# The experts' second layer in earlier slots of an LSTM loop, with two accumulation banks in place of one

## Chip, cores, metric

One core of one Trainium2 chip. The metric is device time in microseconds, median of the runs. The engines are named as in the profile: PE (TensorE matmul) and PEld (its weight load), DVE (VectorE), ACT (ScalarE), POOL (GpSimd), SP (SyncE, which issues the DMAs).

## The reference, cut to what matters

Four residual layers run one after the other on `x` of shape (4, 256, 128): four sequences (B) of 256 steps, 128 features.

```
x = x + attention(x)   # 16 heads, keys at t-1, t, t+1 and one conditional key
x = x + rnn(x)         # h = tanh(xw_t + h @ Wh), 256 steps
x = x + lstm(x)        # gates = xW_t + h @ Wh, 256 steps
x = x + moe(x)         # below
# moe: for e in 4 experts:  y_e = gelu(x @ ew1[e] + eb1[e]) @ ew2[e] + eb2[e]
#      out = sum_e w_be[:, e] * mask[e] * y_e  (top 2 of 4 by a gate on means over all steps)
#      plus a shared expert: gelu(x @ sw1 + sb1) @ sw2 + sb2
```

`ew1` and `sw1` are 128x512, `ew2` and `sw2` are 512x128. The gate needs the mean of the LSTM's output over all steps, so the five networks' outputs are kept and weighted at the end.

## The kernel before, in words

Everything lies in SBUF with the features on the 128 partitions and (step, sequence) along the free axis. The steps are cut into 8 chunks of 32 steps, 128 columns each. A software pipeline written out by hand runs iterations -2 to 8. In iteration i the LSTM does the 32 steps of chunk i; the RNN does 32 steps, 22 ahead of the LSTM; the attention works on chunk i + 2; the five networks ("experts" 0 to 3 and the shared one, 4) work on chunk i - 1. Iterations 0 to 7 have the LSTM, 1 to 7 the experts beside it, and iterations 6 and 7 have no attention left. Iterations 2 to 4 are one hardware loop. Iteration 8 does the experts of the last chunk alone, from a list of its own (`ALONE`).

An iteration has 32 **slots**, one LSTM step each. Each engine has its own program, and all go through the slots in the same order, with semaphores between them. In a slot PE issues, in this order: the LSTM's 12 small matmuls (lines 573, 577; eight on `h_hi`, four on `h_lo`), the RNN's input in slots 10 and 26 (548, 550) and its 3 matmuls (590, 592), the attention's matmuls of that slot, the experts' units of that slot, and one gate of the LSTM's input in slots 11 to 14 and 28 to 31 (555, 557). PE takes its matmuls in that order, so what stands in slot s is ahead of the LSTM's matmuls of step s + 1. Those wait for `h_hi` (DVE, line 1084), the end of a chain that goes from PE's gates through ACT (756), DVE (1077, 1080), ACT (769) and DVE (1084). This chain carries the time of a step; what PE does beside it is free as long as it fits between.

The attention's matmuls are: keys and queries in slots 0 to 7 (481, 488), scores in slots 8 to 13 (503; two blocks each in 8 and 9, then one), the scores turned in slot 15 (513), the weights turned in slot 21 (520), the weights spread over the heads in slots 22 to 29 (535, f16, one block a slot; even blocks go to the queries' bank `q_bank`, odd ones to `h_bank`), and the output projection in slots 24 to 31 (541). DVE multiplies each spread block with the values (1046) in slots 22 to 29, POOL adds.

The experts' work is a list of 40 **units**, each one 128x128 by 128x128 f32 matmul (two MATMUL records in the trace): 20 of the first layer (`W1`, line 604, to `h_bank` and `y_bank` in turn, followed by a gelu on ACT, line 727) and 20 of the second (`W2`, line 616). Four W2 units accumulate one expert's output, which ACT then copies out with the bias (line 737) and counts in `y_ready`. `BESIDE_LSTM` (lines 137, 138) says how many units each slot takes: two of W1 in each of slots 0 to 9, none in 10 to 15, two of W2 in slots 16 to 19, one in each of slots 20 to 31. All five experts accumulate in `y_bank`, so the first unit of expert n waits until ACT has copied out expert n - 1. The last chunk's experts alternate between `k_bank` and `q_bank`.

PE's clock has two levels in the profile, 1.2 GHz (granted clock 0.50) and 2.4 GHz (1.00).

Of the kernel before, what the change touches and what calls it, by code (L numbers as in the profile page):

```python
# [46 lines left out]
CB = CH // P  # L47
STEPS = 32
CHUNK = STEPS * B
NCHUNK = T // STEPS  # L50
# [5 lines left out]
NET = 5  # L56
# [67 lines left out]
class Experts:  # L124
# [7 lines left out]
    def units(self, s):  # L132
# [2 lines left out]


BESIDE_LSTM = Experts([(layer, n) for layer in (W1, W2) for n in range(NET)],
                      [2] * 10 + [0] * 6 + [2] * 4 + [1] * 12)
ALONE = Experts([(W1, 0), (W1, 1), (W2, 0), (W1, 2), (W2, 1), (W1, 3), (W2, 2), (W1, 4), (W2, 3), (W2, 4)], [4] * 10)


# [17 lines left out]
def need(eng, semaphore, count):  # L159

    if not (isinstance(count, int) and count <= 0):
        eng.wait_ge(semaphore, count)


def program(nc, xT, cond_vecs, rows, wq, wk, wv, wo, w_rx, w_rh, w_lx, w_lh, gate_w, time_w, fw1, fw2,
            biases, bias_of, scales, identity, ones_head, spread, lower, out):
    with ExitStack() as ctx:
# [3 lines left out]
        def ps(name, shape):  # L171
            return ctx.enter_context(nc.psum_tensor(name, shape, F32))

        def sem(name):
            return ctx.enter_context(nc.semaphore(name))
# [74 lines left out]
        k_bank, q_bank = ps("k_bank", [P, 512]), ps("q_bank", [P, 512])  # L250
        h_bank, y_bank = ps("h_bank", [P, 512]), ps("y_bank", [P, 512])
# [36 lines left out]
        def spread_ps(c, cb):  # L288
            other = y_bank if early(c) else h_bank
            return (other if cb % 2 else q_bank)[:, 0:3 * CHUNK].rearrange("p (j t) -> p j t", j=3)  # L290
# [4 lines left out]
        def y_ps(c, n):  # L295

            if isinstance(c, int) and c == NCHUNK - 1:
                return (k_bank, q_bank)[n % 2][:, 0:CHUNK]
            return y_bank[:, 0:CHUNK]


        in_x, in_k, in_q, in_v, in_wo, in_rec, in_ffn, in_spread = (sem(n) for n in ("in_x", "in_k", "in_q", "in_v", "in_wo", "in_rec", "in_ffn", "in_spread"))
# [6 lines left out]
        k_done, q_done, k_ready, q_ready = (sem(n) for n in ("k_done", "q_done", "k_ready", "q_ready"))  # L309
# [14 lines left out]
        y_done, y_ready, base_ready = sem("y_done"), sem("y_ready"), sem("base_ready")  # L324
# [106 lines left out]
        def _(pe):  # L431
# [91 lines left out]
            def spread_weights(c, cb):  # L523

                if cb == 0:
                    pe.wait_ge(alpha_rows_ready, c + 1)
                    pe.wait_ge(q_ready, CB * c + CB)
                else:
                    need(pe, term_ready, CB * c + cb - 1)
                    if cb == 1 and not (isinstance(c, int) and c < NCHUNK and c <= 2):  # L530
                        pe.wait_ge(gel_ready, NET * HB * (c - 2))
                    if isinstance(c, int) and c == 0 and cb == 1:
                        pe.wait_ge(av_out_ready, 1)
                for j in range(3):
                    last = pe.matmul(spread_ps(c, cb)[:, j, :], spread_s[:, cb, j, :], alpha_rows[:], start=True,
                                     stop=True, skip_group_check=True)
                last.then_inc(spread_done, 1)
# [69 lines left out]
            def expert_out(c, n, hb):  # L607
                if hb == 0:
                    if isinstance(c, int) and c == NCHUNK - 1:
                        pe.wait_ge(y_ready, NET * c + max(n - 1, 0))  # L610
                    elif n == 0:
                        pe.wait_ge(gel_ready, NET * HB * (c + 1))
                    else:
                        pe.wait_ge(y_ready, NET * c + n)
                pe.wait_ge(gel_ready, NET * HB * c + HB * n + hb + 1)
                pe.matmul(y_ps(c, n), fw2_s[:, n, hb, :], gel[:, n % NHID, hb, :], start=(hb == 0),  # L616
                          stop=(hb == HB - 1)).then_inc(y_done, 1)
# [11 lines left out]
            def iteration(i, do_lstm, do_rec, do_attn, do_experts):  # L629
# [4 lines left out]
                for s in range(STEPS):  # L634
# [10 lines left out]
                    if do_attn:  # L645
                        if 0 <= s - key_slot < CB:
                            project_kq(i + 2, s - key_slot)
                        if next_block(i, s) is not None:
                            project_kq(1, next_block(i, s))
                        for cb in score_blocks(i, s, score_slot):  # L650
                            scores(i + 2, cb)
                        if isinstance(i, int) and i == -2 and s in prologue:
                            prologue[s]()
                        if s == keep_scores_slot(i, score_slot) + 1:
                            turn_scores(i + 2)
                        if isinstance(i, int) and i == 0 and s == MOD_SLOT + 1:
                            modulation()
                        if s == spread_slot - 1:
                            if isinstance(i, int) and i == -2:
                                pe.wait_ge(identity_ready, 1)  # L660
                                pe.wait_ge(spread_ready, 3)
                            turn_weights(i + 2)
                        if 0 <= s - spread_slot < CB:
                            spread_weights(i + 2, s - spread_slot)
                        if 0 <= s - out_slot < CB:
                            project_out(i + 2, s - out_slot)
                    if do_experts:
                        for layer, n, hb in experts.units(s):
                            (hidden if layer is W1 else expert_out)(i - 1, n, hb)
                        if last_one and s == LOGIT_SLOT:  # L670
                            gate_logits()
# [15 lines left out]
        def _(act):  # L687
# [41 lines left out]
            def expert_out(c, n):  # L729

                act.wait_ge(y_done, HB * (NET * c + n + 1))
                bias = vec[:, V_B2 + n:V_B2 + n + 1]
                if n < EXPERTS:
                    dst = y_all[:, n, :, bass.ds(STEPS * c, STEPS)]
                else:
                    dst = acc[:, :, bass.ds(STEPS * c, STEPS)]
                act.activation(dst.rearrange("p b t -> p t b"), by_step(y_ps(c, n)), ACT.Identity,  # L737
                               bias=bias).then_inc(y_ready, 1)
# [545 lines left out]
```

## Time and profile before

| | |
|---|---|
| median of 3 runs | 564.23 us (562.15, 564.23, 564.39) |
| profiled execution, its own time | 562.49 us |
| its span | 560.7 us |
| mean granted clock of PE | 0.612 |
| busy share: PE, DVE, ACT, POOL | 86%, 58%, 40%, 32% |

The span is the time from the first to the last instruction; 1.8 us of the execution's own time lie around it. Stretches of the trace below are cut where ACT starts line 756, so a stretch from slot a to slot b is the time of those steps. Slot 0 of iterations 0 to 7 starts at 83.03, 138.79, 195.77, 254.57, 311.77, 370.11, 428.07 and 480.95 us; the last step starts at 531.31 us. The durations of matmuls overlap: what one costs on PE is read from the start of it to the start of the next.

### The profile page before, as it was taken

The numbers are of one execution on the slowest core, as the hardware profiler recorded it, in microseconds if no ns is written. First come the engines' busy times: TensorE is split into PE (matmuls) and PEld (weight loads), VectorE is DVE, ScalarE is ACT, GpSimd is POOL, SyncE is SP. The second block draws the span as 40 slices with busy tenths as digits, with TensorE's granted clock in tenths as the row PEclk, the third lists the DMA queues.
The fourth block names the chain that finished last, engine by engine and source line by source line (L and its number), as shares of the span: only waits on it lengthen the run. The fifth ranks groups of instructions, "written<-read, shape, count | busy, mean of one in ns | idle before, by whom it ended". The sixth has DMA issues, their size and how long they took to land.

```text
span 560.7 us, 16534 instructions
## 1 busy us (share of the span) xinstructions
PE 479.6 (86%) x5723; PEld 411.3 (73%) x5723; DVE 323.7 (58%) x1749; ACT 225.7 (40%) x1319; POOL 180.3 (32%) x483
## 2 busy tenths in 40 slices
PE   5738699869989999999989999998999988978692
PEld 5437388558867997798779977897789766866582
DVE  2966136567656665676567555767565444444427
ACT  1302214322834364336433554355434533542342
POOL 0506664325342534152515261426143111100000
PEclk9858555555965577557855595569555555555558
DMA  7710000000000000000000000000000000000001
GB/s 231 205 38 1 1 1 2 2 2 2 2 3 1 2 4 2 3 2 1 0 0 0 0 0 0 0 2 3 1 2 3 1 3 1 1 4 1 0 1 38
DMA packets 8136, 7.90 MB, mean 14 GB/s; under 512 B 1831, under 2 KB 6572, under 8 KB 8076
## 3 DMA queue, kind: packets, MB, share of 16 engines
q1 hardware_dynamic: 8076, 7.13, 4.4%
q8 instruction: 34, 0.56, 0.4%
q14 instruction: 26, 0.21, 0.1%
HBM read 6.61 MB, written 0.52 MB: 13 GB/s over the span
## 4 chain that ended last, share of the span: by engine, by line
PE 60%; DVE 19%; ACT 10%; issue 6%; POOL 3%; DMA 1%; ACTq 0%; SPq 0%; DVEq 0%; POOLq 0%
PE gates_bank L573 11%; PE y_bank L616 9%; PE gates_bank L577 6%; PE h_bank L604 5%; PE k_bank L541 4%; DVE cell L1080 4%; ACT cell_bank L769 3%; PE k_bank L481 3%; DVE cell_prod L1077 3%; DVE h_hi L1084 3%; PE y_bank L604 3%; ACT cell L756 3%; PE gates_bank L557 3%; PE k_bank L503 3%; PE q_bank L488 2%
## 5 line engine op out<-in xcount | busy, mean ns | idle before, releaser
L573 PEld LDWEIGHTS gates_bank<-h_hi,wl_parts 128*128 128x128 f16 x2040 | 81.7, 106 | 75.1 <-DVE h_hi L1084 70.5
L573 PE MATMUL gates_bank<-h_hi,wl_parts 128*128 128x4 f16 x2040 | 95.3, 169 | 36.0 <-DVE h_hi L1084 34.8
L840 POOL TENSOR_TENSOR r_lo<-r_full,r_hi 128x4 f16<-128x4 f32 x256 | 51.6, 202 | 215.4 <-ACT r_full L745 213.3
L1077 DVE SCALAR_TENSOR_TENSOR cell_prod<-cell 128x8 f32<-128x8 f32 x256 | 45.1, 176 | 100.2 <-ACT cell L756 96.3
L756 ACT ACTIVATE cell<-gates_bank 128x16 f32<-128x16 f32 x256 | 47.3, 185 | 132.8 <-PE gates_bank L577 125.1
L616 PE MATMUL y_bank<-gel,fw_s 128*128 128x128 f32 x280 | 92.8, 456 | 0.9 <-ACT y_all L737 0.7
L769 ACT ACTIVATE cell_bank<-cell 128x4 f32<-128x4 f32 x256 | 45.4, 177 | 88.5 <-DVE cell L1080 88.5
L1084 DVE SCALAR_TENSOR_TENSOR h_hi<-cell,cell_bank 128x4 f16<-128x4 f32 x256 | 40.4, 158 | 63.5 <-ACT cell_bank L769 63.5
L800 POOL TENSOR_TENSOR prod<-q_s,kd_s 128x384 f32<-128x384 f32 x64 | 64.0, 1001 | 28.4 <-ACT q_s L697 14.7
L616 PEld LDWEIGHTS y_bank<-gel,fw_s 128*128 128x128 f32 x280 | 70.6, 324 | 2.2 <-ACT y_all L737 1.4
L577 PE MATMUL gates_bank<-h_lo,wl_parts 128*128 128x4 f16 x1020 | 66.3, 169 | 0.0
L1080 DVE SCALAR_TENSOR_TENSOR cell<-cell_prod 128x4 f32<-128x4 f32 x256 | 52.6, 206 | 8.7
L744 ACT ACTIVATE r_hi<-rec_bank 128x4 f16<-128x4 f32 x256 | 44.7, 175 | 26.2 <-PE rec_bank L592 23.1
L590 PE MATMUL rec_bank<-r_hi,wr_parts 128*128 128x4 f16 x510 | 50.0, 168 | 1.8 <-ACT r_full L745 1.6
L541 PE MATMUL k_bank<-att,wo_s 128*128 128x128 f32 x128 | 46.1, 461 | 1.3 <-POOL att L818 1.3
L604 PE MATMUL h_bank<-x,fw_s 128*128 128x128 f32 x160 | 45.4, 376 | 1.6 <-DVE x L1070 0.9
L1089 DVE TENSOR_TENSOR h_lo<-cell_bank,h_hi 128x4 f16<-128x4 f32 x256 | 41.5, 162 | 8.9
L577 PEld LDWEIGHTS gates_bank<-h_lo,wl_parts 128*128 128x128 f16 x1020 | 46.2, 105 | 0.1
L592 PE MATMUL rec_bank<-r_lo,wr_parts 128*128 128x4 f16 x255 | 42.5, 167 | 1.3 <-POOL r_lo L840 0.7
L745 ACT ACTIVATE r_full<-rec_bank 128x4 f32<-128x4 f32 x256 | 43.4, 169 | 0.0
L815 POOL TENSOR_TENSOR pair<-term 128x128 f32<-128x128 f32 x64 | 29.2, 456 | 41.5 <-DVE term L1046 31.7
L590 PEld LDWEIGHTS rec_bank<-r_hi,wr_parts 128*128 128x128 f16 x510 | 37.0, 109 | 5.3 <-ACT r_full L745 2.6
(199 smaller groups left out, 881.0 us busy)
## 6 DMA issues: line engine op xcount, KB each, us to landing
fw_s<-in_fw SPq DMA_DIRECT2D x10, 256.0 KB
x_in<-in_xT SPq DMA_DIRECT2D x1, 512.0 KB, 3.6
wk_s<-in_wk SPq DMA_DIRECT2D x1, 512.0 KB, 4.3
wv_s<-in_wv SPq DMA_DIRECT2D x1, 512.0 KB, 5.8
wq_s<-in_wq SPq DMA_DIRECT2D x1, 512.0 KB, 5.8
wo_s<-in_wo SPq DMA_DIRECT2D x1, 512.0 KB, 6.6
out_y<-acc SPq DMA_DIRECT2D x1, 448.0 KB, 3.2
spread_f<-in_spread SPq DMA_DIRECT2D x6, 64.0 KB, 4.3
```

The lines of the kernel that those rows point to most:

```text
L541: pe.matmul(proj_ps, wo_s[:, cb, :], att[:, cb % NATT, :], start=(cb == 0), stop=(cb == CB - 1)).then_inc(proj_done, 1)
L573: pe.matmul(gates_ps[half][:, gate, col, :], wl_parts[:, part, gate * P:(gate + 1) * P], h_hi[:], start=False, stop=False, skip_group_chec ...
L577: last = pe.matmul(gates_ps[half][:, gate, col, :], wl_parts[:, 0, gate * P:(gate + 1) * P], h_lo[:], start=False, stop=True, skip_group_c ...
L590: pe.matmul(dst, wr_parts[:, part, :], r_hi[:], start=False, stop=False, skip_group_check=True)
L604: pe.matmul(hid_ps[hb % 2], fw1_s[:, n, hb * P:(hb + 1) * P], x2[:, :, :], start=True, stop=True).then_inc(hid_done, 1)
L616: pe.matmul(y_ps(c, n), fw2_s[:, n, hb, :], gel[:, n % NHID, hb, :], start=(hb == 0), stop=(hb == HB - 1)).then_inc(y_done, 1)
L756: act.activation(cell[:, 0:4, :], gates_ps[s // HALF][:, :, s % HALF, :], ACT.Tanh, scale=lstm_back).then_inc(gates_ready, 1)
L769: act.activation(cell_tanh, cell[:, 4, :], ACT.Tanh, scale=0.5).then_inc(cell_tanh_ready, 1)
L800: pool.tensor_tensor(prod[:, cb % NPROD, :, :], repeat_mid(q_s[:, cb, :], 3), window(kd_s[:, cb, :]), ALU.mult).then_inc(prod_ready, 1)
L1077: dve.scalar_tensor_tensor(cell_prod[:], cell[:, 0:2, :], 1.0, cell[:, 3:5, :], ALU.add, ALU.mult).then_inc(cell_prod_ready, 1)
L1080: dve.scalar_tensor_tensor(cell[:, 4, :], cell_prod[:, 1, :], 0.5, cell_prod[:, 0, :], ALU.mult, ALU.add).then_inc(cell_ready, 1)
L1084: dve.scalar_tensor_tensor(h_hi[:], cell[:, 2, :], 1.0, cell_tanh, ALU.add, ALU.mult).then_inc(h_hi_ready, 1)
```

## The change

Of the experts' second layer, 4 units go to slots 10 and 11, 15 to slots 12 to 16 (three each) and the last to slot 17; slots 18 to 31 have none. Odd experts (1 and 3) accumulate in `q_bank`, even ones stay in `y_bank`. An expert's first unit now waits for the copy of the expert two before it. Expert 1's first unit waits as well until all queries of the iteration are out of `q_bank`, and the first spread block, which goes to `q_bank`, waits until expert 3 is out of it. The amount of work is the same; iteration 8 and its list are not touched.

```
 BESIDE_LSTM = Experts([(layer, n) for layer in (W1, W2) for n in range(NET)],
-                      [2] * 10 + [0] * 6 + [2] * 4 + [1] * 12)
+                      [2] * 10 + [2, 2] + [3] * 5 + [1] + [0] * 14)
...
-            return y_bank[:, 0:CHUNK]
+            return (y_bank, q_bank)[n % 2][:, 0:CHUNK]
...
                     pe.wait_ge(q_ready, CB * c + CB)
+                    if not (isinstance(c, int) and c <= 2):
+                        pe.wait_ge(y_ready, NET * (c - 2) - 1)
...
-                        pe.wait_ge(y_ready, NET * c + n)
+                        need(pe, y_ready, NET * c + n - 1)
+                        if n == 1 and not (isinstance(c, int) and c + 3 >= NCHUNK):
+                            pe.wait_ge(q_ready, CB * (c + 3) + CB)
```

## Rows read from the trace of the kernel before

**Rows 1.** Page, section 2: granted clock of PE in 40 equal slices.

```profile
PEclk9858555555965577557855595569555555555558
```

**Rows 2.** Iterations 3, 6, 7: us, busy (instructions) of PE, PEld, DVE, ACT, POOL; PEclk.

```profile
254.57:311.77 57.20, 53.59 (x709) 47.22 (x707) 36.14 (x200) 26.57 (x165) 22.65 (x60) 0.65 0.00 0
...
428.07:480.95 52.88, 46.48 (x587) 39.05 (x585) 24.74 (x164) 24.54 (x153) 7.61 (x36) 0.50 0.01 2
480.95:531.31 50.36, 41.42 (x489) 33.61 (x488) 23.14 (x157) 20.82 (x106) 2.65 (x13) 0.50 0.01 1
```

**Rows 3.** Busy time by stretch: slots 22 to 31 of iterations 0, 1 and 2.

```profile
121.09:138.79 17.70, 14.83 (x204) 12.77 (x200) 13.10 (x62) 4.95 (x41) 9.32 (x28) 0.50 0.01 3
...
177.00:195.77 18.77, 18.36 (x222) 17.08 (x220) 13.30 (x62) 6.22 (x43) 9.16 (x28) 0.50 0.01 1
235.69:254.57 18.88, 18.50 (x224) 17.29 (x222) 13.34 (x62) 6.45 (x43) 9.14 (x27) 0.50 0.01 1
```

**Rows 4.** Timeline of PE, slot 29 of iteration 3 (start, us, line, idle before).

```profile
305.60 0.40 PE L573 MATMUL gates_bank<-h_hi,wl_parts 128*128 128x4 f16 x8
...
306.32 0.74 PE L541 MATMUL k_bank<-att,wo_s 128*128 128x128 f32 x2
306.86 0.63 PE L616 MATMUL y_bank<-gel,fw_s 128*128 128x128 f32 x2
307.28 0.53 PE L557 MATMUL gates_bank<-x,wlx_s 128*128 128x64 f32 x2
307.60 0.40 PE L573 MATMUL gates_bank<-h_hi,wl_parts 128*128 128x4 f16 x8
```

**Rows 5.** Timeline of PE, end of slot 27 of iteration 0, which has no experts.

```profile
131.25 0.37 PE L573 MATMUL gates_bank<-h_hi,wl_parts 128*128 128x4 f16 x8 [0.42 <-DVE h_hi L1084]
```

**Rows 6.** Timeline of PE, slots 9 to 11 of iteration 3, at 2.4 GHz.

```profile
270.99 0.62 PE L503 MATMUL k_bank<-prod,ones_head_s 128*16 128x128 f32 x12
271.54 0.49 PE L604 MATMUL h_bank<-x,fw_s 128*128 128x128 f32 x2
271.87 0.39 PE L604 MATMUL y_bank<-x,fw_s 128*128 128x128 f32 x2
272.10 0.35 PE L573 MATMUL gates_bank<-h_hi,wl_parts 128*128 128x4 f16 x8
...
273.82 0.35 PE L573 MATMUL gates_bank<-h_hi,wl_parts 128*128 128x4 f16 x8 [0.26 <-DVE h_hi L1084]
...
274.36 0.41 PE L503 MATMUL k_bank<-prod,ones_head_s 128*16 128x128 f32 x6
275.02 0.28 PE L555 MATMUL gates_bank<-bias_of_s,bias_parts 68*128 68x256 bf16 x1 [0.26 <-DVE x L1060]
```

**Rows 7.** Timeline of PE, end of slot 12 of iteration 3, at 1.2 GHz.

```profile
276.81 0.69 PE L557 MATMUL gates_bank<-x,wlx_s 128*128 128x64 f32 x2
277.37 0.38 PE L573 MATMUL gates_bank<-h_hi,wl_parts 128*128 128x4 f16 x8
```

**Rows 8.** Timeline of PE, iteration 6: end of slot 7 (two units), then slot 12.

```profile
440.06 0.63 PE L604 MATMUL y_bank<-x,fw_s 128*128 128x128 f32 x2
440.65 0.37 PE L573 MATMUL gates_bank<-h_hi,wl_parts 128*128 128x4 f16 x8
...
447.86 0.67 PE L557 MATMUL gates_bank<-x,wlx_s 128*128 128x64 f32 x2
449.02 0.37 PE L573 MATMUL gates_bank<-h_hi,wl_parts 128*128 128x4 f16 x8 [0.49 <-DVE h_hi L1084]
```

**Rows 9.** Busy time by stretch: slots 10 and 11 of iteration 3, then slots 12 and 13.

```profile
272.67:275.79 3.12, 2.36 (x39) 1.59 (x40) 1.99 (x11) 1.00 (x9) 1.86 (x5) 1.00 0.00 0
275.79:279.60 3.81, 3.81 (x62) 2.87 (x62) 1.67 (x11) 1.02 (x9) 1.16 (x3) 0.50 0.00 0
```

**Rows 10.** Second-layer matmuls (page, section 5), and ACT's copy of an expert (line 737).

```profile
L616 PE MATMUL y_bank<-gel,fw_s 128*128 128x128 f32 x280 | 92.8, 456 | 0.9 <-ACT y_all L737 0.7
...
L737 ACT ACTIVATE y_all<-y_bank,vec x28: 463/483/491, 169.9 to 525.6; 128x128 f32<-128x128 f32 x16, 128x128 f32 x12
```

## The prediction

> **What bounds the kernel now.** I read the page first, then the timeline of PE slot by slot, then stretches cut at slot borders. The page gives PE 86% busy, but a step bound by its chain and a step bound by PE look alike there, so the limit has to be read per slot. On the timeline the test is the LSTM's first matmul (line 573): if its row shows idle time that `h_hi` ended, the chain set the step and PE had room; if the row before runs into it, PE set the step. In slot 12 of iteration 6 the chain sets it, with 0.49 us idle [rows 8]; in slot 29 of iteration 3 PE does, with no idle, and the step takes 307.60 - 305.60 = 2.00 us [rows 4]. A step that only its chain sets takes 52.88 / 32 = 1.65 us (iteration 6, nearly all of it such steps) [rows 2]. Iteration 3 takes 57.20 us, 4.3 more [rows 2], and these stand in two places: slots 0 to 3, where keys, queries and first-layer units meet, and slots 22 to 31, where the spread, the output projection, the LSTM's input and one second-layer unit meet. The change touches the second place and fills slots 10 to 17.
>
> PE's clock is the other thing to see. In the 40 slices it is near 5 tenths, with a rise once in each of iterations 1 to 5 and none in 6 and 7 [rows 1]; by stretches iteration 3 has 0.65, iterations 6 and 7 have 0.50, which is 1.2 GHz throughout [rows 2]. In iteration 3 it is at 2.4 GHz up to the end of slot 11 and at 1.2 GHz in slots 12 and 13 [rows 9].
>
> **What a unit costs.** At 1.2 GHz, from its start to the next matmul's, 307.28 - 306.86 = 0.42 us [rows 4]. At 2.4 GHz two units take 272.10 - 271.54 = 0.56 us, the second 0.23, the first 0.33 as it follows another kind of matmul [rows 6]; so three take 0.33 + 0.23 + 0.23 = 0.79.
>
> **Part 1: slots 18 to 31 lose 16 units in each of iterations 1 to 7.** The unit in slots 22 to 31 is on the path only where PE sets the step. Iteration 0 shows these slots with the same attention and no experts: 17.70 us, against 18.77 to 18.88 in iterations 1 to 5 (five rows) [rows 3]. So the gain is 18.84 - 17.70 = 1.14 us in each, 5.7 us in all, though ten units by 0.42 would be 4.2 in each: the rest lay under the chain, which DVE's multiplications lengthen here. In iteration 0 the step out of slot 27 waits 0.42 us for `h_hi` [rows 5], which is chain and stays. Bounds: 0.9 to 1.4 each, since the DVE work falls a little differently when PE is early. In iterations 6 and 7 there is no attention and the steps are chain-bound there: no gain. In slots 18 to 21 I count nothing, as the units there fit.
>
> **Part 2: slots 10 to 17 in iterations 1 to 5.** All depends on the clock. It fell after slots 10 and 11, which hold no expert unit: 39 matmuls in 3.12 us [rows 9]. In slots 0 to 9, with two units each, it stayed. The change puts two or three units into exactly the slots after which it fell, so I take it that 2.4 GHz lasts through slot 16. The Trainium skill, "TensorE: Matmul & The Clock Gate", Part 1, says that the throttled state is the default and that activity releases it; the rows agree in direction, and by that rule too the filled slots would keep the high level.
>
> At 2.4 GHz, slot 12 or 13 has: the LSTM and RNN matmuls 0.54 us (273.82 to 274.36 in slot 11), one score block 0.28 (half of 271.54 - 270.99) [rows 6], three units 0.79, one gate about 0.25 (0.56 at 1.2 GHz in slot 12 [rows 7], which includes the handover). Sum 1.86 against 1.65: 0.2 over, with bounds 0.05 and 0.3. Two slots in five iterations: 2.0 us. Slot 10 of iterations 2 to 4 has 0.26 idle and takes two units at 0.56 [rows 6], part of which the ends of the scores before hide: 0.1 each, 0.3 us in all. In slot 11 the units run in the 0.26 us in which PE waits for `x1` [rows 6] and the room after: nothing. Slots 14 to 17 hold one gate, the turned scores or nothing beside three units: they fit. Part 2 costs 2.3 us, bounds 0.5 to 3.5.
>
> **Part 3: slots 10 to 17 in iterations 6 and 7, at 1.2 GHz.** With two units alone a slot has 440.65 - 440.06 - 0.42 = 0.17 us left [rows 8], so a third costs 0.42 - 0.17 = 0.25: slots 15 and 16. In slots 12 to 14 a gate stands beside them. Alone, it starts at 447.86; its second matmul starts 0.67 - 0.42 = 0.25 later, against 0.11 in slot 29 (0.53 - 0.42) [rows 4, 8], so the change of kind costs 0.14 and the gate holds PE for 0.32 (307.60 - 307.28) + 0.14 = 0.46, to 448.32. The LSTM starts at 449.02: 0.70 free. Three units need 1.27, so each of the three slots is 0.57 over. With 0.3 for slots 10 and 11 (the RNN's input and the gates' bias beside two units; between 0 and 0.5) iteration 6 pays 3 x 0.57 + 2 x 0.25 + 0.3 = 2.5 us. In iteration 7 the RNN has ended by slot 10 and each slot has 0.08 more room: 2.0. Together 4.5 us, if the clock stays. It may rise there: these slots become as full as slots 0 and 1 of the other iterations, after which it rose. If it rises after slot 11 or 12, some 1.0 us is left. I take 3.7, nearer the upper end, as the rows show 0.50 in all of these iterations [rows 2].
>
> **Part 4: the banks and the waits.** PE's idle time before second-layer matmuls is 0.9 us in all 280, 0.7 of it for ACT's copy [rows 10]; that is all that a second bank can give in the old order. The Trainium skill, "Perfetto Trace Analysis", Optimizing Tensor Performance, wants independent groups rotated through banks so that copies overlap the next group; by that rule one would expect a gain, by the row it is at most 0.9 us. In the new order the second bank has a use: an expert starts in the slot in which the one before it ends, and a copy takes 0.48 us [rows 10], which PE would wait for. With the copy of the expert two before it, one to two slots earlier, there is no wait. The wait for the queries stands in slot 12, and they are copied out in slots 0 to 7; the wait before the first spread stands in slot 22, and expert 3 ends in slot 15. Expert 0 waits in slot 10 for the last gelu; its unit ends by 272.10 [rows 6], the gelu a copy's length later at most, about 272.7, and the units of slot 10 are not due before 272.10 + 0.54 + 0.28 = 272.92. All cost nothing; a late one would hold PE's whole queue, the next step first. On ACT the copies follow the units, five an iteration as before. No DMA is moved.
>
> **The sum.** -5.7 + 2.3 + 3.7 = +0.3 us, on an execution of 562.49 us: 562.8. That execution is near the low end; with the three runs the four known times average 563.4, so for a median I say 563.7. With this spread, a difference under 0.5% (2.8 us) can't be told from none.
>
> **Rivals.**
>
> *Faster: the dense slots are hidden.* The clock rises in iterations 6 and 7 too (1.0 us left of part 3), and slots 12 and 13 at 2.4 GHz are at their low bound (0.5 us). Then -5.7 + 0.5 + 1.0 = -4.2: 559.2. For it: the clock rose after slots no fuller than these. Against: iterations 6 and 7 ran two units a slot for ten slots at 0.50. The Trainium skill's rule on activity, named above, speaks for this one.
>
> *Slower: the high clock does not hold.* Place: slots 12 to 16 of iterations 1 to 5. At 1.2 GHz slot 12 has no room left (276.81 runs into 277.37) [rows 7], so three units cost some 1.2 us there and in slot 13, 0.57 in slot 14, about 0.6 in slot 15 and 0.25 in slot 16: 3.8 an iteration, 3.4 more than at 2.4 GHz. It decides from the first iteration that loses the clock: one gives 567.1, all five +17, 580.7. Against it: it held in every slot with units. For it: it fell in each of the five iterations between slots 11 and 12, and emptier slots 26 to 31 may put off the rise in slots 0 to 3.
>
> *Slots 22 to 31 don't get shorter*, because DVE holds them: part 1 gives half, 566.5. Against: iteration 0 does the same DVE work in 17.70 us.
>
> **Chances.** Forecast (within 2.8 us of no change) 0.52; faster rival 0.22; clock lost in some iteration 0.21; the last 0.05, so slower 0.26. The range reaches down to the faster rival's upper half, 560.0, and up past the loss of one iteration's clock, 568.0; the likeliest case alone spans 561 to 566.
>
> **What would show it.** Right: slots 22 to 31 of iterations 1 to 5 at about 17.7 us; granted clock of iterations 1 to 5 higher than 0.65, at 1.00 through slot 16; slots 12 and 13 at about 1.85 us there; slots 12 to 14 of iterations 6 and 7 at about 2.2 us at 0.50; no idle of PE on `y_ready` or `q_ready`. Wrong: 0.50 in slots 12 to 16 of an early iteration, a clock that rises in 6 or 7, or slots 22 to 31 still near 18.8.

## The result and the profile after

The changed kernel takes 558.8 us (median of four runs, 558.47 to 559.77) against 564.1 for the kernel before (four runs, 562.15 to 564.39): ratio 0.9916, interval 0.9894 to 0.9937. That is 0.8% faster; the prediction was 563.7 us, no measurable change, with a range from 560.0, so the range missed too. On another chip the changed kernel gave 559.00 us, ratio 0.993 (0.9912 to 0.9948). The profiled execution is 558.47 us with a span of 556.7, against 562.49 and 560.7, and the mean granted clock is 0.675 against 0.612. The diff's new lines shift the line numbers: 555, 557, 573, 577, 590, 592 and 535 are 2 higher in the trace after, 616 is 620, 840 is 844, and the chain's lines in ACT and DVE are 4 higher.

The page of the changed kernel: busy share and count by engine, and the granted clock in 40 slices.

```profile
PE 437.6 (79%) x5723; PEld 379.1 (68%) x5723; DVE 319.7 (57%) x1749; ACT 225.6 (41%) x1319; POOL 180.8 (32%) x483
...
PEclk9957555555896579757965797579755575557567
```

Beside [rows 1] each of iterations 1 to 5 now has a longer high stretch, and iterations 6 and 7, which had none, each have a short one. By stretches of the changed kernel (iterations 3, 6, 7; the columns of [rows 2]):

```profile
251.94:308.00 56.06, 47.85 (x709) 42.09 (x707) 35.18 (x200) 26.75 (x164) 22.76 (x61) 0.74 0.00 0
421.41:476.23 54.82, 41.82 (x587) 37.00 (x585) 24.83 (x165) 24.59 (x153) 7.34 (x36) 0.56 0.01 2
476.23:528.43 52.20, 36.70 (x490) 32.10 (x488) 23.30 (x157) 21.25 (x108) 2.80 (x13) 0.57 0.01 1
```

Iteration 3 loses 1.14 us, iterations 6 and 7 grow by 1.94 and 1.84. The emptied slots 22 to 31 of iterations 0, 1 and 2 in the changed kernel, beside [rows 3]:

```profile
121.58:139.31 17.73, 14.85 (x204) 12.80 (x201) 13.12 (x62) 4.95 (x40) 9.28 (x28) 0.50 0.01 3
177.54:195.29 17.75, 14.92 (x204) 12.83 (x201) 13.15 (x62) 4.95 (x41) 9.64 (x29) 0.50 0.01 1
234.35:251.94 17.59, 15.22 (x204) 13.17 (x202) 12.53 (x62) 5.15 (x40) 9.59 (x29) 0.50 0.00 1
```

With experts and without, these slots now take nearly the same time. The filled slots of iteration 3, beside [rows 9] (changed kernel: slots 10 and 11, 12 and 13, 14 to 17):

```profile
270.24:273.85 3.61, 3.61 (x62) 3.05 (x65) 2.12 (x11) 1.49 (x11) 2.40 (x5) 1.00 0.00 0
273.85:277.30 3.45, 3.45 (x61) 3.00 (x60) 1.49 (x10) 1.50 (x10) 0.71 (x3) 1.00 0.00 0
277.30:283.76 6.46, 5.62 (x86) 4.84 (x84) 3.64 (x24) 3.62 (x22) 0.86 (x4) 1.00 0.00 0
```

The clock stays at 1.00 to the end of slot 17. Slots 12 and 13 take 1.73 us each. The middle cut of [rows 9], 275.79, is not where the step of slot 12 starts (276.29) but where the clock falls; cut at the starts of the steps, slots 10 and 11 of the kernel before took 3.62 us and slots 12 and 13 took 3.31. The timeline of PE in the changed kernel shows slot 13 term by term:

```profile
275.09 0.34 PE L575 MATMUL gates_bank<-h_hi,wl_parts 128*128 128x4 f16 x8
...
275.54 0.41 PE L503 MATMUL k_bank<-prod,ones_head_s 128*16 128x128 f32 x6
275.88 0.49 PE L620 MATMUL q_bank<-gel,fw_s 128*128 128x128 f32 x2
276.20 0.61 PE L620 MATMUL y_bank<-gel,fw_s 128*128 128x128 f32 x4
276.65 0.33 PE L559 MATMUL gates_bank<-x,wlx_s 128*128 128x64 f32 x2
276.82 0.34 PE L575 MATMUL gates_bank<-h_hi,wl_parts 128*128 128x4 f16 x8
```

From start to start: the LSTM and RNN 0.45, the score block 0.34, three units 0.77, the gate 0.17; in all 1.73, with no idle time. Beside [rows 7] and [rows 8], iteration 6 of the changed kernel by windows (slots 12 to 16):

```profile
441.79:443.98 2.19, 2.19 (x26) 2.19 (x24) 0.75 (x5) 0.50 (x4) 0.20 (x1) 0.50 0.01 4
443.98:446.17 2.19, 2.19 (x26) 2.19 (x24) 0.75 (x5) 0.90 (x6) 0.20 (x1) 0.50 0.00 0
446.17:448.17 2.00, 2.00 (x26) 2.00 (x25) 0.76 (x5) 0.97 (x5) 0.20 (x1) 0.66 0.00 0
448.17:449.80 1.63, 1.38 (x24) 1.19 (x23) 0.75 (x5) 0.98 (x5) 0.20 (x1) 1.00 0.05 10
449.80:451.43 1.63, 1.38 (x24) 1.19 (x23) 0.75 (x5) 0.50 (x5) 0.20 (x1) 1.00 0.00 0
```

PE sets slots 12 and 13 at 1.2 GHz, 2.19 us each; during slot 14 the clock rises, and slots 15 and 16 are chain again. The timeline of PE in the emptied slots 28 and 29 of iteration 3 in the changed kernel, beside [rows 4]:

```profile
304.01 0.37 PE L575 MATMUL gates_bank<-h_hi,wl_parts 128*128 128x4 f16 x8
...
305.06 0.53 PE L559 MATMUL gates_bank<-x,wlx_s 128*128 128x64 f32 x2
305.77 0.37 PE L575 MATMUL gates_bank<-h_hi,wl_parts 128*128 128x4 f16 x8 [0.18 <-DVE h_hi L1088]
```

Slot 29 had run into the next step's matmul; now PE waits 0.18 us there for `h_hi`. Last, beside [rows 10], the second-layer matmuls of the changed kernel (line 620; the last number is PE's idle time before them):

```profile
L620 PE MATMUL y_bank<-gel,fw_s 128*128 128x128 f32 x168 | 32.7, 323 | 0.0
L620 PE MATMUL q_bank<-gel,fw_s 128*128 128x128 f32 x128 | 23.4, 312 | 0.0
```

PE never waits for a bank there.

The table cuts each profiled execution by the steps' starts: sums over iterations 1 to 5 for four groups of slots, slots 10 to 17 of iterations 6 and 7 together, and the stretch from the last LSTM step's start to the end of the span ("last stage"). "Before, again" and "changed, again" are second profiles of the same two kernels; the others are the experiments below. All in us. The medians come from several chips; each ratio below is to the kernel before on the same chip.

| kernel | 0–9 | 10–17 | 18–21 | 22–31 | 6, 7: 10–17 | last stage | median |
|---|---|---|---|---|---|---|---|
| before | 94.69 | 66.98 | 33.37 | 94.25 | 26.23 | 29.38 | 564.1 |
| before, again | 97.75 | 67.00 | 33.31 | 94.19 | 26.23 | 29.19 | (564.36) |
| changed | 93.98 | 67.00 | 32.94 | 88.18 | 29.83 | 28.25 | 558.8 |
| changed, again | 93.41 | 67.19 | 32.91 | 88.30 | 29.74 | 28.24 | 559.00 |
| two a slot | 95.03 | 66.35 | 32.75 | 88.33 | 27.56 | 28.96 | 557.68 |
| old list in 6, 7 | 96.28 | 67.24 | 32.90 | 88.42 | 26.25 | 28.25 | 556.27 |
| one bank | 93.57 | 81.85 | 32.89 | 88.24 | 35.50 | 28.25 | 578.80 |
| gap, then three | 96.56 | 80.92 | 32.84 | 88.40 | 30.53 | 28.83 | 574.74 |
| `r_lo` after the cell | 97.78 | 66.40 | 32.86 | 94.09 | 26.07 | 29.05 | 563.80 |
| two a slot, old in 6, 7, `r_lo` | 99.74 | 65.84 | 32.38 | 87.91 | 26.05 | 28.92 | 556.89 |
| two a slot, old in 6, 7 | 95.35 | 66.16 | 32.73 | 88.17 | 26.25 | 28.25 | 555.22 |
| new list in 6, 7 alone | 94.97 | 67.01 | 33.35 | 94.19 | 30.00 | 28.94 | 566.49 |

From the first row to the third: -0.70, 0.0, -0.43, -6.07, +3.61 and -1.13, with +0.18 in slots 22 to 31 of iterations 6 and 7 and +0.5 ahead of iteration 1: -4.0, which is the difference of the spans. The medians are further apart, 5.3 us, since the profiled execution of the kernel before (562.49) lies 1.6 us under the median of its runs, and that of the changed kernel 0.3.

### The profile page after: what moved, and what is told of

Read it like the earlier page. It is cut to its first block, busy times and chain, and to the rows that moved or that the text cites. A ratio compares the mean times of both kernels' runs of the same rounds, so it can differ in the third digit from the quotient of the medians.

```text
span 556.7 us, 16534 instructions
## 1 busy us (share of the span) xinstructions
PE 437.6 (79%) x5723; PEld 379.1 (68%) x5723; DVE 319.7 (57%) x1749; ACT 225.6 (41%) x1319; POOL 180.8 (32%) x483
## 4 chain that ended last, share of the span: by engine, by line
PE 51%; DVE 25%; ACT 11%; issue 7%; POOL 4%; DMA 1%; DVEq 0%; SPq 0%; POOLq 0%; ACTq 0%
PE gates_bank L575 10%; PE gates_bank L579 5%; DVE cell L1084 5%; PE h_bank L606 5%; ACT cell_bank L773 4%; DVE h_hi L1088 4%; DVE cell_prod L1081 4%; ACT cell L760 4%; PE k_bank L481 3%; PE y_bank L606 3%; PE y_bank L620 3%; PE k_bank L503 3%; PE q_bank L620 3%; PE gates_bank L559 2%; PE k_bank L543 2%
## 5 line engine op out<-in xcount | busy, mean ns | idle before, releaser
L575 PE MATMUL gates_bank<-h_hi,wl_parts 128*128 128x4 f16 x2040 | 93.7, 168 | 73.9 <-DVE h_hi L1088 72.4
L575 PEld LDWEIGHTS gates_bank<-h_hi,wl_parts 128*128 128x128 f16 x2040 | 80.5, 104 | 104.7 <-DVE h_hi L1088 101.9
L1081 DVE SCALAR_TENSOR_TENSOR cell_prod<-cell 128x8 f32<-128x8 f32 x256 | 42.6, 167 | 100.8 <-ACT cell L760 95.5
L804 POOL TENSOR_TENSOR prod<-q_s,kd_s 128x384 f32<-128x384 f32 x64 | 64.2, 1005 | 27.1 <-ACT q_s L701 13.9
L1090 DVE SCALAR_TENSOR_TENSOR cell_bank<-cell,cell_bank 128x4 f32<-128x4 f32 x256 | 40.7, 159 | 0.0
L606 PE MATMUL y_bank<-x,fw_s 128*128 128x128 f32 x160 | 39.6, 339 | 0.0
```

Of the source, the lines that this page charges most:

```text
L575: pe.matmul(gates_ps[half][:, gate, col, :], wl_parts[:, part, gate * P:(gate + 1) * P], h_hi[:], start=False, stop=False, skip_group_chec ...
L606: pe.matmul(hid_ps[hb % 2], fw1_s[:, n, hb * P:(hb + 1) * P], x2[:, :, :], start=True, stop=True).then_inc(hid_done, 1)
L804: pool.tensor_tensor(prod[:, cb % NPROD, :, :], repeat_mid(q_s[:, cb, :], 3), window(kd_s[:, cb, :]), ALU.mult).then_inc(prod_ready, 1)
L1081: dve.scalar_tensor_tensor(cell_prod[:], cell[:, 0:2, :], 1.0, cell[:, 3:5, :], ALU.add, ALU.mult).then_inc(cell_prod_ready, 1)
```

## The experiments

**Two units in every slot.** Against the changed kernel:

```diff
-                      [2] * 10 + [2, 2] + [3] * 5 + [1] + [0] * 14)
+                      [2] * 20 + [0] * 12)
```

> The changed kernel (two banks, its waits), with two second-layer units in each of slots 10 to 19 and none later. Theory (units cost nothing at 2.4 GHz, and what the change lost lies in the full slots 11 to 14 of iterations 6 and 7): slots 12 to 14 of iterations 6 and 7 cost 0.1 to 0.2 us each in place of 0.5, slots 12 and 13 of iterations 1 to 5 are back at 1.61, 3 us less than the changed kernel: about 556. Rival (two units a slot do not keep the clock up): 0.50 from slot 12 on, slots 12 and 13 of iterations 1 to 5 at 2.4 us, 7 us more: about 564 to 566.

Measured 557.68 us, ratio to the kernel before 0.9892 (0.987 to 0.9913), nearer the theory's 556 than the rival's 564, and the slots are the theory's. Slots 12 to 14 of iterations 6 and 7 take 1.76 and 1.68 us instead of 2.0 to 2.2, and slots 10 to 17 there cost 27.56 - 26.23 = 1.3 us instead of 3.6. In iterations 1 to 5 slots 12 and 13 take 1.60 to 1.64: the third unit there was worth about 0.1 a slot. The emptied slots gain the same (88.33). The last stage and slots 0 to 9 are 0.7 and 1.0 us longer than in the changed kernel, and the clock rises later there: 13.1 us after the last step's start instead of 11.3, and 8.4 after iteration 5's instead of 4.6.

**The old list in iterations 6 and 7.** Against the changed kernel:

```diff
+LAST_TWO = Experts([(layer, n) for layer in (W1, W2) for n in range(NET)],
+                   [2] * 10 + [0] * 6 + [2] * 4 + [1] * 12)
...
+    if isinstance(i, int) and NCHUNK - 2 <= i < NCHUNK:
+        return LAST_TWO
...
-                        if s == BASE_SLOT and experts is BESIDE_LSTM:
+                        if s == BASE_SLOT and experts is not ALONE:
```

> The changed kernel, with the old list of slots in iterations 6 and 7 alone. Theory (the full slots cost 3.6 us in these two iterations, and nothing else there changes): slots 10 to 17 of iterations 6 and 7 back at 13.3 and 12.9 us, about 555.2. Rival (the last stage gains from the early end of the second layer in iteration 7, 1.1 us): about 556.3. Rival (the loss is taken back elsewhere): 558.8.

Measured 556.27 us, ratio 0.9873 (0.9844 to 0.9902). Slots 10 to 17 of iterations 6 and 7 are back at 26.25, so the change's price there is 29.83 - 26.25 = 3.6 us. The profiled execution gives 2.3 of it back in slots 0 to 9, as the clock rises 9.0 and 9.4 us after the start of iterations 2 and 3, against 6.5 and 4.5 in the changed kernel. The median is that of the first rival (556.3), but not for its reason: the last stage is as short as in the changed kernel, 28.25 us.

**The new list with one bank.** Against the kernel before, the new counts alone:

```diff
-                      [2] * 10 + [0] * 6 + [2] * 4 + [1] * 12)
+                      [2] * 10 + [2, 2] + [3] * 5 + [1] + [0] * 14)
```

> The kernel before with the new list alone: all experts in the one bank, each waiting for the copy of the expert before it. Theory (the second bank is what makes three units a slot possible): in slot 13 expert 2 follows expert 1 and PE waits some 0.6 us for the copy, in slot 14 expert 3 follows expert 2, some 0.2 us; over seven iterations 5 to 6 us more than the changed kernel: about 564. Rival (the bank is worth at most the 0.9 us of idle time that the kernel before shows): 559 to 560.

Measured 578.80 us, ratio 1.028 (1.0256 to 1.0303): the expectation missed by far. The second-layer matmuls of this kernel (line 616; [rows 10] had 0.9 us of idle time in all):

```profile
L616 PE MATMUL y_bank<-gel,fw_s 128*128 128x128 f32 x280 | 66.4, 376 | 11.4 <-ACT y_all L737 11.4
```

These are 20 waits of 0.57 us on the mean, in slots 13, 14 and 16, which have no room. One of them, in slot 13 of iteration 6, on the timeline of PE:

```profile
457.73 0.77 PE L616 MATMUL y_bank<-gel,fw_s 128*128 128x128 f32 x2
459.09 1.22 PE L616 MATMUL y_bank<-gel,fw_s 128*128 128x128 f32 x4 [0.59 <-ACT y_all L737]
460.10 0.53 PE L557 MATMUL gates_bank<-x,wlx_s 128*128 128x64 f32 x2
460.42 0.40 PE L573 MATMUL gates_bank<-h_hi,wl_parts 128*128 128x4 f16 x8
```

The step takes 3.14 us against 2.19 in the changed kernel. The unit before the wait takes 1.36 us from its start to the next one's, where a unit costs 0.42: the step loses 0.94, and only 0.59 of it shows as idle time, since the matmuls before and after the wait no longer overlap. By the table slots 10 to 17 cost 20.5 us more than with two banks, of which 11.4 are idle time; the lost overlap and the clock, which in iterations 2 to 5 falls in slot 14 or 15 instead of 17 or 18, are not told apart in the rest. The gain of the emptied slots is there (88.24), so that gain comes from the counts alone, and the second bank only keeps it from being lost. The Trainium skill, "Perfetto Trace Analysis", Matmuls, would rotate independent groups through banks; in the new order the trace agrees, with 11.4 us of waits in one bank and none in two, where in the old one there were 0.7 us.

**A gap, then three units.** Against the changed kernel; slots 10 and 11 have no unit, slots 12 to 17 three each, slot 18 the last two:

```diff
-                      [2] * 10 + [2, 2] + [3] * 5 + [1] + [0] * 14)
+                      [2] * 10 + [0, 0] + [3] * 6 + [2] + [0] * 13)
```

> The changed kernel with no unit in slots 10 and 11, three in each of slots 12 to 17 and two in slot 18. Theory (the units of slots 10 and 11 keep the clock up, and it is the clock that makes the full slots free): the clock falls to 0.50 at slot 12 of iterations 1 to 5 as before, slots 12 and 13 take 2.5 to 2.8 us until it rises again about slot 14, 2 to 2.5 us an iteration: about 570. If it does not rise again: 577. Rival (full slots cost little at either clock): 559.

Measured 574.74 us, ratio 1.0217 (1.0175 to 1.026), between the 570 and the 577 that were expected; the clock comes back, in slots 13 to 17. Iteration 3 of this kernel by windows: parts of slots 10 and 11, then slots 12, 13, 14, and 15 to 17 (the column after POOL is the clock):

```profile
278.00:281.07 3.07, 2.31 (x49) 1.57 (x50) 1.83 (x10) 0.82 (x7) 2.08 (x4) 0.96 0.00 0
281.07:283.90 2.83, 2.83 (x34) 2.41 (x35) 0.77 (x5) 0.51 (x5) 0.47 (x2) 0.50 0.00 0
283.90:286.72 2.82, 2.82 (x32) 2.41 (x30) 0.77 (x5) 0.98 (x5) 0.20 (x1) 0.50 0.00 0
286.72:288.91 2.19, 2.19 (x26) 2.19 (x24) 0.77 (x5) 1.23 (x6) 0.20 (x1) 0.50 0.00 0
288.91:294.92 6.01, 6.01 (x68) 5.82 (x67) 3.13 (x19) 2.33 (x16) 0.63 (x3) 0.54 0.00 0
```

After the two slots without units the clock falls, as before the change, and the same slot 12 costs 2.83 us at 1.2 GHz that costs 1.73 at 2.4. Over iterations 1 to 5 slots 10 to 17 cost 80.92 - 67.00 = 13.9 us more, 2.8 an iteration. So the two units in slots 10 and 11 are what keeps the clock up through slots 12 to 16. The price of the rival in which it is lost was about right for slots 12 to 14 (1.2, 1.2 and 0.57 us over 1.65 forecast, 1.18, 1.17 and 0.54 here in iteration 3); this list has three units in slot 17 and two in slot 18 besides, so the sum is not the rival's.

**Both kernels again**, for a second profile of each:

> The kernel before, unchanged, profiled in another execution. Theory (when the clock rises in slots 0 to 3 and in the last stage is a matter of the execution, not of the list of slots): slots 0 to 9 of iterations 1 to 5 differ from the 94.7 us of the first profile by up to 2 us, and the stretch after the last LSTM step from its 29.4 us by up to 1 us, with the time at which the clock rises. Rival (both belong to the kernel): the same rises, 8.3 us after slot 0 in iterations 2 and 4 and 14.1 us after the last step, and the same times within 0.2 us.

> The changed kernel, unchanged, profiled in another execution and timed beside the others. Theory: slots 10 to 31 of iterations 1 to 7 within 0.3 us of the first profile, as the clock holds through slot 16 in all of them; slots 0 to 9 and the last stage move with the clock's rise by up to 2 us and 1 us; median 558 to 560. Rival: these two stretches repeat within 0.2 us.

The kernel before took 564.36 us (one run), the changed one 559.00 (six runs, 557.40 to 560.11). Slots 10 to 17, 18 to 21 and 22 to 31 repeat within 0.2 us. Slots 0 to 9 of the kernel before don't: 94.69 and 97.75. The clock's rise in iterations 1 to 5 comes 3.9, 8.3, 4.2, 8.4, 4.7 us after slot 0 in the first execution and 9.7, 9.2, 4.8, 8.8, 8.3 in the second; in the changed kernel 4.4, 6.5, 4.5, 6.4, 4.6 and 4.0, 6.0, 4.1, 6.2, 4.4. In iteration 1 these ten slots take 18.45 us after a rise at 3.9 and 20.01 after one at 9.7: some 0.3 us for each us. So slots 0 to 9 of the kernel before move with the execution, by more than the 2 us expected; in the changed kernel they and the last stage differ by 0.6 and 0.01 us, and the last stage of the kernel before differs by 0.2.

**`r_lo` after the cell.** Slots 14 to 17 had become shorter than the chain's 1.65 us, though the chain had not been touched. In the kernel before, slots 14 and 15 of iteration 3 (both without units) differ by 0.04 us. On DVE's timeline:

```profile
280.02 0.20 DVE L1080 SCALAR_TENSOR_TENSOR cell<-cell_prod 128x4 f32<-128x4 f32 x1
...
281.67 0.16 DVE L1080 SCALAR_TENSOR_TENSOR cell<-cell_prod 128x4 f32<-128x4 f32 x1
```

and on POOL's, in the same kernel:

```profile
280.01 0.20 POOL L840 TENSOR_TENSOR r_lo<-r_full,r_hi 128x4 f16<-128x4 f32 x1 [1.46 <-ACT r_full L745]
281.67 0.23 POOL L840 TENSOR_TENSOR r_lo<-r_full,r_hi 128x4 f16<-128x4 f32 x1 [1.46 <-ACT r_full L745]
```

The two start within 0.01 us of each other, and one of them takes some 0.04 us longer: the cell in slot 14, `r_lo` in slot 15. Only the cell is on the chain. The experiment, against the kernel before, has POOL wait for the cell:

```diff
+                        if do_lstm:
+                            pool.wait_ge(cell_ready, STEPS * i + s + 1)
                         pool.tensor_tensor(r_lo[:], r_full[:, ring, :], r_hi[:], ALU.subtract).then_inc(r_lo_ready, 1)
```

> The kernel before with one wait more: POOL starts r_lo only when DVE has finished the cell of the same step (cell_ready). Nothing else. Theory (what makes a step that only its chain sets take 1.65 us at one time and 1.60 at another is whether DVE's cell, 0.161 us alone, runs beside POOL's r_lo, which makes it 0.186 to 0.203): cell at 0.161 in nearly all steps with an RNN step, 0.025 to 0.04 us less in some 175 steps, 5 to 6 us in all: about 558. Rival (the 0.04 us come from PE's clock): no change, 564. Rival (the later r_lo holds up the RNN on PE): slower than 564.

Measured 563.80 us, ratio 1.0013 (1.0 to 1.0026), where about 558 was expected. The cell's line in the kernel before (ns least, median, most):

```profile
L1080 DVE SCALAR_TENSOR_TENSOR cell<-cell_prod x256: 161/188/461, 83.5 to 531.7; 128x4 f32<-128x4 f32 x128
```

and with the wait:

```profile
L1082 DVE SCALAR_TENSOR_TENSOR cell<-cell_prod x256: 161/161/461, 83.5 to 532.2; 128x4 f32<-128x4 f32 x128
```

`r_lo` holds the cell in no step any more, and a step that only its chain sets takes 1.61 to 1.62 us instead of 1.64 to 1.65. So the mechanism holds and the total does not follow: the steps outside slots 0 to 9 of iterations 1 to 5 gain 2.7 us in all where 5 to 6 were expected, and those slots take 97.78 us, as in the second execution of the kernel before, with the rise at 8.5 us or later in four of five iterations.

How long the cell is held, its end tells. In the kernel before it takes more than 0.17 us in 192 of 256 steps, and each time it ends 0.01 to 0.02 us after the POOL instruction that had started before it. In 155 of them that is `r_lo`. In the other 37 it is a longer one of POOL's, as in slot 27 of iteration 0 (DVE, then POOL):

```profile
130.34 0.46 DVE L1080 SCALAR_TENSOR_TENSOR cell<-cell_prod 128x4 f32<-128x4 f32 x1
130.33 0.45 POOL L815 TENSOR_TENSOR pair<-term 128x128 f32<-128x128 f32 x1 [0.76 <-DVE term L1046]
```

With the wait for the cell 38 such steps are left, none of them beside `r_lo`. The Trainium skill, "SBUF — State Buffer", Who interferes with whom, says that a DVE instruction with two SBUF inputs contends with a GpSimd instruction that reads SBUF, and that the order of issue decides which of them blocks. The trace agrees: one of the two is held, the cell to the end of POOL's instruction, which makes 0.04 us beside an `r_lo` of 0.20 us and 0.14 to 0.30 us beside an add of 0.45.

**Both improvements and the wait.** The old list in 6 and 7, two units in every slot of the others, and the wait above:

> The changed kernel with two units in each of slots 10 to 19 in iterations 1 to 5, the old list in iterations 6 and 7, and the wait of r_lo for the cell. Theory (the three effects add): 558.8 less 3.6 (old list in 6 and 7), less 0.8 (slots 12 and 13), less 4 to 5 (cell): about 550. Rival (the wait adds nothing): 554.5.

Measured 556.89 us, ratio 0.9887 (0.9865 to 0.991): neither the 550 of the theory nor the 554.5 of the rival. Every group of slots from 10 on is the shortest of the table, but the clock rises 6.7 to 12.0 us after slot 0, in iteration 5 falls and rises again at 17.0, and slots 0 to 9 take 99.74.

**The same without the wait.** Against "the old list in iterations 6 and 7":

```diff
-                      [2] * 10 + [2, 2] + [3] * 5 + [1] + [0] * 14)
+                      [2] * 20 + [0] * 12)
```

> The changed kernel with two units in each of slots 10 to 19 in iterations 1 to 5 and the old list in iterations 6 and 7, without the wait of r_lo. Theory (stretches add, and what is left is when the clock rises in slots 0 to 3): slots 10 to 21 of iterations 1 to 5 at 19.8 us each as in the kernel with two units a slot everywhere, iterations 6 and 7 at 69.3 and 33.9 us for slots 10 to 31 and 0 to 9 together less than there by 2.3; about 555.5, with slots 0 to 9 between 94 and 98 us. Rival (the late rises seen with the old list in iterations 6 and 7 belong to it): 557 or more, slots 0 to 9 at 96 us or more.

Measured 555.22 us (550.91 to 556.99), ratio 0.983 (0.9797 to 0.9862): the lowest median here, 1.7% under the kernel before, and what the theory had expected (555.5, slots 0 to 9 between 94 and 98).

**The new list in iterations 6 and 7 alone.** Against the kernel before, which keeps its list and bank in iterations 1 to 5:

```diff
+LAST_TWO = Experts([(layer, n) for layer in (W1, W2) for n in range(NET)],
+                   [2] * 10 + [2, 2] + [3] * 5 + [1] + [0] * 14)
...
+    if isinstance(i, int) and NCHUNK - 2 <= i < NCHUNK:
+        return LAST_TWO
...
+            if isinstance(c, int) and c >= NCHUNK - 3:
+                return (y_bank, q_bank)[n % 2][:, 0:CHUNK]
...
+                    elif isinstance(c, int) and c >= NCHUNK - 3:
+                        pe.wait_ge(y_ready, NET * c + n - 1)
```

> The kernel before, with the new list and the second bank in iterations 6 and 7 alone. Theory (the full slots cost 3.6 us there and nothing in iterations 1 to 5 depends on it): slots 10 to 17 of iterations 6 and 7 at 15.2 and 14.6 us; 3.6 more, and the clock's rise in slot 14 of iteration 7 sets the rise in the last stage at 11.3 us after the last step, which takes 1.1 us off it: 563.5 less 1.1 plus 3.6 is about 566. Rival (the clock's rise in the last stage is a matter of the execution alone): 567 in the mean, the rise anywhere between 11.3 and 14.1.

Measured 566.49 us, ratio 1.0039 (1.0023 to 1.0055), with the kernel before at 564.44 in the same comparison: 2.1 us slower. Slots 10 to 17 of the two iterations cost 30.00 - 26.23 = 3.8 us. In iteration 6 the clock does not rise, and the slots take 15.88, 2.6 more than before; in iteration 7 it rises 23.8 us after slot 0 and they take 14.12, 1.2 more. The last stage is 28.94, 0.4 shorter than in the kernel before and not the 1.1 of the changed kernel: its rise comes at 13.1 us, not at the 11.3 of the theory, though the clock rises in iteration 7 here too. The median lies between the theory's 566 and the rival's 567.

## Why the prediction missed

The sum's terms, as forecast and as the two profiled executions show them:

| step of the prediction | forecast | measured |
|---|---|---|
| Part 1, slots 22 to 31 of iterations 1 to 5 | -5.7 | -6.07 |
| slots 18 to 21 ("I count nothing") | 0 | -0.43 |
| Part 2, slots 10 to 17 of iterations 1 to 5 | +2.3 | 0.0 |
| Part 3, slots 10 to 17 of iterations 6 and 7 | +3.7 | +3.61 |
| Part 4, banks and waits | 0 | 0 |
| not in the sum: slots 0 to 9, last stage, the rest | 0 | -0.70, -1.13, +0.7 |
| sum | +0.3 | -4.0 |

**Part 1 held.** The emptied slots take 17.6 to 17.8 us, as iteration 0 had foretold; they take 17.5 to 17.8 in every kernel whose list empties them, with one bank or two. What lengthens the chain there in iteration 0 is not DVE's multiplications, as the prediction had it, but POOL's adds: in slots 23 to 30 the cell starts 0.42 us after the step, as in slots 20 to 22 and 31, and is then held to the end of an add; it takes 0.30 to 0.46 us instead of 0.19, and these steps take 1.75 to 1.91 us instead of 1.64. In slots 18 to 21, where nothing was counted, slot 18 of iterations 2 to 4 goes from 1.77 to 1.64 us on the mean, nearly all of the 0.43.

**Part 2 is the step that failed: a cost of 2.3 us that came out as none.** The clock stayed up through slot 16, as argued, and "a gap, then three" shows that it hangs on slots 10 and 11. The size was wrong. Over iterations 1 to 5 slots 12 and 13 cost 0.78 us (forecast 2.0) and slot 10 cost 0.44 (forecast 0.3), while slot 11 gained 0.54 and slots 14 to 17 gained 0.66, where the sum had nothing. First, slots 12 and 13 cost 0.08 over 1.65 each, not 0.2. Term by term, 1.86 was forecast and 1.73 came: the LSTM and RNN take 0.45 instead of 0.54, since the matmuls on `h_hi` and `h_lo` follow each other closer when PE is late (0.21 us from start to start) than when they wait for the chain (0.28); the gate takes 0.17 instead of 0.25, which had been halved from a row at 1.2 GHz that began with a hand-over; the score block takes 0.06 more, the units 0.02 less. Second, slot 10 of iterations 2 to 4 cost 0.14 each, but slot 11 there went from 1.90 to 1.74; in iteration 3 PE's waits for `x1` and `h_hi` in it are gone, and what else shortened it was not tried. Third, slots 14 to 16 went from 1.65 to 1.60 there: with the timing moved, the cell is no longer held by `r_lo`. The experiment on `r_lo` shows that this is worth some 0.03 us a step, and its kernel also shows a chain step 0.01 to 0.02 us shorter at 2.4 GHz (1.59 to 1.60 in slots 4 and 9 of iterations 2 to 4, 1.61 to 1.62 in slots 12 to 16 at 1.2); that the cell is what shortened these slots was read from the trace of the changed kernel, where the cell takes 0.16 us in slots 14 and 15 of iteration 3, and not tried by itself in the new order. The measured 0.0 lies under the low bound of 0.5, which had no gain in it.

This step is 2.3 of the 4.3 us between the sum and the two profiled executions. It does not make the miss alone: without it the forecast would have been 561.4, inside the range and still no measurable change. Part 1 and slots 18 to 21 add 0.8, and what the sum left out, below, 1.1.

**Part 3 was right in its sum and partly by chance.** Slots 12 and 13 of iteration 6 take 2.19 us, forecast 2.2; and where the clock did not rise at all, in "the new list in 6, 7 alone", iteration 6 pays 2.6 us, forecast 2.5. In the changed kernel the clock rises in slot 14 of both, so slots 15 and 16 cost nothing, which the prediction had named as what would make it wrong; slots 10 and 11 cost 0.5 us in iteration 6 and 0.3 in iteration 7.

**Part 4 held** for the changed kernel: no wait for a bank. The row from the old order (0.9 us) says nothing of the new one, as the text said; but how much the second bank then carries, 20.5 us of slots 10 to 17, had not been worked out.

**The rival that came nearest in time, "the dense slots are hidden" (559.2), was not what happened.** Its half on slots 12 and 13 was nearly right (0.05 us each forecast, 0.08 measured); of its other half, the clock did rise in iterations 6 and 7, but in slot 14, too late to leave 1.0 us of part 3: 3.6 us were paid. Its time is close by slots that it does not name.

**What the sum left out is the clock's rise elsewhere.** In the last stage it comes 11.3 us after the last step's start instead of 14.1 and 13.6, and the stage is 28.25 us instead of 29.38 and 29.19; all executions of the table with a rise at 11.3 to 11.5 have 28.24 or 28.25, those at 12.8 to 13.3 have 28.83 to 29.05. In slots 0 to 9 the two profiles of the changed kernel are 0.7 to 4.3 us under the two of the kernel before. Whether the change moves the rise or the execution does, the profiles leave open. Two executions of the same kernel before differ by 3.1 us in slots 0 to 9; "old list in 6, 7", alike in iterations 1 to 5, has late rises again; and its last stage, which has the old list just ahead of it, is as short as the changed kernel's. The medians speak for the change: they differ by 5.3 us and, on the other chip, by 4.4, and the slots that repeat from profile to profile give 2.5 to 2.7 of that, so that some 2 us are left for these two places. By what the change would bring the rise forward is not shown. The prediction's sum put these two places at nothing (a later rise in slots 0 to 3 stands only among the points for its slower rival), and it should have had a term of some us of either sign there. (A small slip: its four known times average 563.3, not 563.4.)

## What to carry to other kernels

Work moved behind a dense stretch can be nearly free while PE's clock is still up and dear once it has fallen (slot 12: 1.73 against 2.83 us), so the empty slots to fill first are the ones right after the dense stretch, without a gap. Cost each slot against the chain by its own neighbours at the same clock, and give iterations with another load another list: with the old list in the last two and two units a slot in the others the gain doubles, 0.8% to 1.7%, each against the kernel before on the same chip. Groups that follow each other in one slot need a second bank, even if the old order showed almost no wait for the first. Where a short DVE instruction is on the chain, look at what POOL runs beside it: one add in each of slots 23 to 30 of iteration 0 puts 0.11 us or more on its step; moving these adds was not tried.

## What the runs showed of the hardware

The cell, a DVE instruction of 128x4 elements, ends 0.01 to 0.02 us after POOL's instruction in all of the 192 steps of the kernel before in which POOL holds it: 0.20 us instead of 0.16 beside `r_lo`, up to 0.46 beside an add of 128x128 elements. When the two start within 0.01 us of each other, either can be held, the cell (0.16 to 0.20) or `r_lo` (0.20 to 0.23). The place at which PE's clock rises differs from execution to execution of one kernel by up to 6 us (3.9 and 9.7 in iteration 1), and the times of the kernel before spread roughly with it: on one chip 561.83 to 562.07 us at a mean clock of 0.617 and 563.16 to 564.15 at 0.609 and 0.610. Why the rise comes later in both kernels in which POOL waits for the cell stays open. It is not one execution: their mean clock is 0.596 to 0.611 over twelve runs against 0.609 to 0.617 without the wait on the same chip, and 0.634 to 0.644 against 0.647 to 0.655 (on another chip) for the second pair.
